# Waiting chunk by chunk before the coefficient matmuls of an attention block (PE)

### What is the reference?

```python
q = feature_map((x @ Wq + bq).reshape(b, s, H, HD))   # exp(-x*x/2)
k = feature_map((x @ Wk + bk).reshape(b, s, H, HD))
v = (x @ Wv + bv).reshape(b, s, H, HD)
coeff = jnp.sum(q * k, axis=-1, keepdims=True)         # one number per token and head
out = (coeff * v).reshape(b, s, H * HD)
return out @ Wo + bo
```

### Which lines change?

The wait of PE on the last of the eight q*k chunks stood ahead of all eight coefficient matmuls. It is replaced by a wait inside their loop: matmul c waits for chunk c alone. Nothing is computed differently, and the matmuls stand at the same place in PE's order.

```diff
-        wait("pe", "ve", qk_done[7])
         coeff_done = None
         for c in range(NCH):
+            wait("pe", "ve", qk_done[c])
             fn = lambda tt, _c=c: tt.matmul(
                 B2[0:16, 0:T], IND[:, _c * 16:(_c + 1) * 16], sc[:, _c * T:(_c + 1) * T],
                 start=(_c == 0), stop=(_c == NCH - 1))
```

### What does the profiler show before the change?

One profiled execution on the slowest core, in us unless ns is written; L12 is line 12 of the kernel. 1 busy time (PEld: TensorE's weight loads), 2 busy tenths in 40 slices (PEclk: granted clock), 3 DMA queues, 4 the chain that ended last, 5 costly groups with the idle time before them and its releaser, 6 DMA issues.

```text
span 3079.1 us, 58020 instructions; the slowest of 8 cores (3064.9 to 3079.1 us)
## 1 busy us (share of the span) xinstructions
PE 2625.9 (85%) x22240; PEld 2077.5 (67%) x22240; DVE 897.0 (29%) x1920; ACT 526.0 (17%) x1201; POOL 1196.9 (39%) x1059
## 2 busy tenths in 40 slices
PE   0029979998899979998799978999799988999799
PEld 0008757786688857886587856787577866788568
DVE  0012351314421252224422144123522244221530
ACT  0011231112211131112211031111211123110310
POOL 1015305550255405552155603554055512555045
PEclk9999989999999999999999999999899999999999
DMA  9970230103201040102301041011401032010400
GB/s 146 180 180 1 71 123 28 56 1 124 69 29 56 22 159 13 59 25 91 102 28 56 1 138 56 28 56 46 148 15 70 1 110 83 28 42 1 168 25 28
DMA packets 48316, 205.21 MB, mean 67 GB/s; under 512 B 6040, under 2 KB 6040, under 8 KB 42928
## 3 DMA queue, kind: packets, MB, share of 16 engines
q1 hardware_dynamic: 43920, 176.20, 16.5%
q0 software_dynamic: 4128, 25.30, 5.4%
HBM read 201.61 MB, written 25.17 MB: 74 GB/s over the span
## 4 chain that ended last, share of the span: by engine, by line
PE 73%; DVE 10%; DMA 6%; issue 3%; ACT 3%; DVEq 2%; another core or an unknown queue 1%; POOL 1%; ACTq 0%; SPq 0%; POOLq 0%
PE P L434 55%; PE P L570 4%; PE P L502 3%; DVE yecB L299 2%; PE P L610 2%; PE P L512 2%; DMA Wab<-w_attn 2%; PE P L252 2%; DVE yecA L299 1%; PE P L224 1%; DVEq L118 1%; DMA Wexp<-w_exp 1%; DVE SAB L302 1%; DMA Wab<-w_attn_bf 1%; DMA w_attn_bf<-Wab 1%
## 5 line engine op out<-in xcount | busy, mean ns | idle before, releaser
L424 POOL TENSOR_TENSOR yecA<-SAA,SCA 128x512 bf16<-128x512 bf16 x512 | 589.5, 1155 | 1319.7 <-ACT SCA L399 891.2
L434 PE MATMUL P<-yecA,Wexp 128*128 128x256 bf16 x8192 | 935.0, 273 | 10.7 <-POOL yecA L424 8.9
L434 PE MATMUL P<-yecB,Wexp 128*128 128x256 bf16 x8192 | 921.1, 273 | 0.0
L434 PEld LDWEIGHTS P<-yecA,Wexp 128*128 128x128 bf16 x8192 | 784.9, 98 | 142.4 <-issue 51.4
L434 PEld LDWEIGHTS P<-yecB,Wexp 128*128 128x128 bf16 x8192 | 790.1, 98 | 118.1 <-issue 27.4
L424 POOL TENSOR_TENSOR yecB<-SAB,SCB 128x512 bf16<-128x512 bf16 x512 | 591.5, 1159 | 386.3 <-PE P L434 380.8
L452 DVE TENSOR_TENSOR XT<-XT,P 128x512 f32<-128x512 f32 x128 | 79.4, 682 | 652.0 <-PE P L434 652.0
L224 PE MATMUL P<-SAA,onescol 128*1 128x256 bf16 x192 | 25.8, 278 | 207.4 <-DVE SAA L211 206.8
L224 PEld LDWEIGHTS P<-SAA,onescol 128*1 128x1 bf16 x192 | 14.5, 84 | 216.9 <-issue 213.0
L502 PE MATMUL P<-SAB,Wab 128*128 128x256 bf16 x512 | 76.4, 299 | 52.6 <-DVE SAB L302 35.2
L244 ACT ACTIVATE yecA<-SAA 128x512 bf16<-128x512 bf16 x96 | 60.4, 629 | 311.8 <-PE P L252 184.4
(11 more groups left out here) (129 smaller groups left out, 1973.4 us busy)
## 6 DMA issues: line engine op xcount, KB each, us to landing
Wab<-w_attn_bf SPq DMA_DIRECT2D x256, 512.0 KB, 4.1
Wexp<-w_exp POOLq DMA_DIRECT2D x8, 2048.0 KB, 50.4
XT<-x_in SPq DMA_DIRECT2D x16, 1024.0 KB, 4.9
x_out<-XT SPq DMA_DIRECT2D x16, 1024.0 KB, 4.2
Wab<-w_attn POOLq DMA_DIRECT2D x16, 512.0 KB, 12.0
w_attn_bf<-Wab SPq DMA_DIRECT2D x16, 512.0 KB, 8.9
id<-c_id POOLq DMA_DIRECT2D x1, 32.0 KB, 2.9
IND<-c_ind POOLq DMA_DIRECT2D x1, 32.0 KB, 2.6
```

What stands on the lines that cost most here:

```text
L424: yd = inc("gp", lambda g, _c=c0, _e=e, _p=pp: g.tensor_mul(yec[:, _p * 2 * T:(_p + 1) * 2 * T].rearrange("p (h n) -> p h n", h=2), sa[:, ...
L434: fn = lambda tt, _e=e, _c=c, _dj=dj, _p=pp, _h=half, _bk=bank, _lo=lo: tt.matmul(_bk[:, _lo:_lo + T], Wexp[:, ((_e * NCH + _c) * D + _dj ...
```

### How long did it take before?

| | before |
|---|---|
| time, median of 2 runs | 3081.3 us (3077.39 to 3085.2) |
| the profiled execution, its own time | 3080.6 us |
| its span on the slowest core (core 5) | 3079.1 us |
| spans of the eight cores | 3064.9 to 3079.1 us |
| PE busy | 2625.9 us, 85% of the span |
| DVE, ACT, POOL busy | 29%, 17%, 39% |
| chain that ended last: PE | 73% |
| chain that ended last: line 434, the expert matmuls | 55% |
| mean granted clock of TensorE on core 5 | 0.981 of full speed |

### What did the forecast say?

It took PE to be bound at the end of Q/K by the last step's chain. Seven matmuls at 0.11 us give 0.76, taken as 0.7 us; 16 x 0.7 = 11 us less gives 3069 us, range 3046 to 3080.

### What happened to the run time?

Change in run time: -0.43%.

| | before | after |
|---|---|---|
| time, median | 3080.56 us (14 runs) | 3067.13 us (15 runs) |
| ratio | | 0.9957, 95% interval 0.9946 to 0.9968 |
| profiled execution, its own time | 3080.6 us | 3065.94 us |
| its span, slowest core | 3079.1 us (core 5) | 3064.4 us (core 2) |
| spans of the eight cores | 3064.9 to 3079.1 us | 3054.7 to 3064.4 us |

The kernel is 0.43% faster: 3080.56 x 0.0043 = 13.2 us, with 9.9 to 16.6 us from the interval. The medians are over all executions; the ratio leaves out those in which one die ran disturbed.

What follows compares the result with a forecast made beforehand.

Steps and rivals of the forecast that it cites:

- The idle time: End of Q/K: PE idles about 2 us per phase, 32.0 us in all; seven matmuls moved there gain 0.7 us each phase.
- some hundredths: Possible cost in us of the new wait right before the last coefficient matmul, so 0.76 us was taken as 0.7.
- Seven of the eight chunks are there before PE goes idle: Chunk 6 is written at 423.2 us, PE goes idle at 424.1 us; seven coefficient matmuls run at once, the eighth waits.
- The copy of the coefficients moves up and is no limit: After the coefficient matmuls: the copy to Cf moves up by as much as the V matmuls and does not limit.
- The gain shifts through to the end: After the V matmuls start earlier, PE runs in order, so 16 x 0.7 = 11 us, 0.4%, reaches the end.
- The clock, a small chance: Tile B's V part: work in the gap could raise its clock from 0.83 to 1.00, 27 us in 8 pairs; small chance.
- The strongest way to the other side: Tile A's V part: its clock falls too, 30 us lost against 11 gained, giving 3100 us; no chance of its own stated.

### Why was the prediction right, and where it was lucky?

The main cause of the 13.2 us (0.9957, interval 0.9946 to 0.9968): seven of the eight coefficient matmuls of each attention phase moved from behind PE's wait for the last q*k chunk into the idle time ahead of it, so that the V matmuls start earlier. The same move keeps tile A's clock up, the second and smaller cause (4.1 us, below). From the end of DVE's eighth product to the first V matmul it took 1.10 us (tile A: 1.25 us less half of the 0.30 us at half clock) and 1.11 us (tile B) before, and 0.35 us in both after: 0.75 us x 8 + 0.76 us x 8 = 12.1 us. With seven more matmuls behind the wait the kernel took 12.0 us more (1.0039); with seven of them left out altogether, and the idle time empty, it took 11.4 us less (0.9963). The mean span of the eight cores moved by 16.3 us more and 8.9 us less in these two, since the clock moved too.

The 12.1 us are what the stretch from the product to the V part lost. What came of them differs by tile. From its first Q matmul to the end of its V part tile A gained 0.90 + 0.36 - 0.02 = 1.24 us a pair, 9.9 us in all. Tile B gained 0.76 - 0.22 - 0.19 = 0.35 us a pair, 2.8 us in all. With the change in tile A alone, run on another chip, the eight pairs of tiles in the profiled execution were 14.1 us shorter, against 12.6 us with it in both. So for tile B the shorter way from the wait to the V part is shown, but not that it gains anything once tile A has the change.

- The idle time is PE waiting for the last step's chain, the end of the wait does not move, and seven matmuls of 0.11 us each come out from behind it. Right. Predicted 0.7 us a phase, 0.76 us in the timeline (the V part began 0.96 us after the last wait before and 0.20 us after it now). The "some hundredths" set aside for the new wait were not needed.
- Seven of the eight chunks are there before PE goes idle, so seven run at once. Right: seven run back to back behind the last K matmuls, and only the eighth waits, 1.23 us in tile B.
- The copy of the coefficients moves up and is no limit. Right: two kernels with the same filled idle time, one with the copy early and one with it late (DVE waiting 8.3 and 20.6 us for it), gave 0.9968 and 0.9966. In the changed kernel, tile B of the first pair, the copy ends at 421.88 us and the first matmul that reads it starts at 422.28 us, behind eight V matmuls.
- The gain shifts through to the end. Right in sum: the expert phases and both O parts keep their length to 0.01 us a pair, and 12.6 us arrive at the end. But in tile B 0.41 of the 0.76 us of each pair were given back in its Q, K and V parts, and tile A's higher clock made up for it.
- The clock, a small chance that tile B's V part would rise from 0.83 to 1.00. The clock counted for more than that sentence allowed, and in other places. The premise that tile A has 1.00 came from one pair: 21 of its 64 phases had half clock, and over all of them tile A had 0.30 us at half clock between product and V part and 0.82 us in the V part, and the change took both away. That is 0.15 + 0.36 = 0.51 us a pair, 4.1 us. In tile B the stretches before and in the V part became 0.19 and 0.22 us longer, 3.3 us given back. The two nearly cancel, and so a sum that left the clock out came out right; that is luck.
- The strongest way to the other side, tile A's V part at a lower clock: it went to full clock instead. It can happen, though: with seven coefficient matmuls left out, and so nothing in the idle time, tile A's V part took 13.47 us instead of 12.54.

That the clock is a cause of its own is shown by the kernel with seven extra matmuls ahead of the wait and all eight still behind it: nothing between the wait and the V part is shorter, PE does more, and it took 10.5 us less (0.9966, interval 0.9952 to 0.998; 7.0 us in the profiled pairs). In tile A this holds over all eight kernels. In the four that fill its idle time with seven matmuls, none of 64 phases each had half clock between the eighth product and the end of the V part. In the four that leave it empty, 21 (the kernel before), 36 (seven extra matmuls behind the wait), 41 (the change in tile B alone) and 52 (seven left out) had it. In tile B there is no such order: its V part had 4.21 to 6.35 us at half clock with its idle time filled and 3.79 to 6.93 us with it empty.

Each half of the move was measured alone. Filling the idle time with nothing shortened gave 7.0 us over the eight pairs (7.4 us in the mean span of the cores). Shortening what follows the wait with the idle time left empty gave 6.9 us (8.9 us), because tile A's clock took back part of the path's 12.1 us: its V part was 0.93 us longer a pair. The change does both and gave 12.6 us. By tile the gains do not add up: the change in tile A alone gave 16.9 us, in tile B alone 6.8 us, both together 13.2 us. What stays open is why tile B's clock came out lower with the change in both tiles than with it in tile A alone (V part 19.30 against 18.60 us). Where its half-clock stretches fall was seen, what places them was not tested. Nor is the length of tile B's V part told by the time at half clock alone: half of PE's busy time at 0.50, the time lost there, was 3.37 us before and 2.79 us after, and yet the part did not get shorter, since the rest of it grew from 15.71 to 16.51 us. At full clock it is hardly longer, as far as four phases tell: the one phase without any half clock before took 17.44 us, the three after 17.45, 17.46 and 17.72 us. So the growth seems to come with the stretches at half clock and to go by where they fall, but which wait they lengthen was not isolated; the interleaved chain's matmul (line 285), waiting for DVE, is one candidate with 10.1 us of idle time over the slowest core's span against 7.4 us.

### What carries over to other kernels?

When PE waits for the last of several inputs and then runs one matmul for each of them, let each matmul wait for its own input: all but one move into the idle time. What is won at the wait is the number moved times their spacing, read from the timeline as the distance from the wait's end to the next work, and not the fall in idle time; the kernel with seven extra matmuls ahead of the wait had the same smaller idle time and nothing shorter there. Whether it reaches the end is read from the stretches behind it: in tile B more than half was given back. With gains of a few tenths of a per cent, read the granted clock over all pairs and cores before and after, since it can add or take as much as the change itself.

### What was not expected of the hardware?

- A kernel got faster by doing more: seven unused matmuls in an idle time of about 2 us brought 0.34%, with the mean granted clock of the cores at 0.986 to 0.990 against 0.981 to 0.985 before. The Trainium skill, "TensorE: Matmul & The Clock Gate", section "What's actually happening", says that the clock is throttled by default and that activity releases it. The trace of this run agrees. But with the same seven matmuls behind the wait the clock was 0.979 to 0.984, so what counted was where they stood.
- The clock fell after idle time that was short and surrounded by work. With seven coefficient matmuls left out, core 5 in the first pair, PE was idle for 2.19 us, ran eight V matmuls at full clock, and the granted clock fell to 0.50 at 375.8 us, 1.3 us after the end of the idle time; PE's timeline:

```profile
374.51 0.27 PE L551 MATMUL P<-SCA,IND 128*16 128x256 bf16 x1 [2.19 <-DVE SCA L541]
374.71 1.05 PE L570 MATMUL P<-SAA,Wab 128*128 128x256 bf16 x8
375.69 0.34 PE L585 MATMUL P<-CfA,EXPD 16*128 16x256 bf16 x1
375.96 0.59 PE L252 MATMUL P<-yecB,onescol 128*1 128x256 bf16 x2
376.48 1.89 PE L570 MATMUL P<-SAA,Wab 128*128 128x256 bf16 x8
378.30 0.39 PE L585 MATMUL P<-CfA,EXPD 16*128 16x256 bf16 x1
378.62 1.30 PE L570 MATMUL P<-SAA,Wab 128*128 128x256 bf16 x8
379.86 0.28 PE L585 MATMUL P<-CfA,EXPD 16*128 16x256 bf16 x1
```

The eight V matmuls take 1.05 us at the 2.4 GHz level and 1.89 us at 1.2 GHz. With seven matmuls in the same idle time the V part had no half clock in any of 64 phases. The price of an idle time is thus paid in a later stage than the one where it stands: PE looks fully busy there, and the row of the wait does not show it.

- A change in the phases of one tile moved the clock in the other tile's untouched phases, both ways: tile A's V part 0.31 us longer with the change in tile B alone, tile B's 0.48 us shorter with the change in tile A alone.
